# Seven common PSUM banks instead of six, three of them open to maxima, and one bank instead of two for the value products, in a planned transformer kernel on one core

## What was changed

The common banks go from six to seven and the value banks from two to one, eight in all as before. The planner lets maxima run three ahead of their reductions instead of two; exponentials still three. All weights of the planner's choice are other numbers. No step is added, taken out or changed: what changes is the order of the steps, the bank that each is given, and the waits that follow from both.

```
--- before.py
+++ after.py
@@ -223,16 +223,16 @@
 LOADED = {"w_ada": 0., "w_mod": 3., "trig": 4., "mask": 6., "setup": 9., "late": 13.}
 LINK = {"pe": .35, "act": .22, "dve": .2, "pool": .15, "sp": 0.}
 TABLE = {"exp": 1, "l1_exp": 1, "router_exp": 1, "gate": 1, "expert_h": 2, "gate_h": 2, "mlp_h": 3}
-BANKS, MAX_BANKS, EXP_BANKS, PV_BANKS = 6, 2, 3, 2
-TABLE_LOAD, TABLE_KEPT = 1.3, -130.721
+BANKS, MAX_BANKS, EXP_BANKS, PV_BANKS = 7, 3, 3, 1
+TABLE_LOAD, TABLE_KEPT = 1.3, -143.9017
 RUN_OF = {("mlp_h", 0): True, ("mlp_h", FC - 1): False, ("gate_h", None): True, ("expert_h", 2 * E - 1): False}
-EAGER = {"chain": 0.4005, "rows": 0.2561, "max": 0.1002, "exp": 0.0224, "pv": -0.1116, "tables": 0.2095}
-URGE = ((0.635, 0.099, -0.344, -0.066, 0.264, 0.027, -0.328, -2.376),
-        (0.276, -0.005, 0.402, -0.008, 0.043, -0.252, -1.471, -2.1),
-        (0.516, -0.105, 0.134, -0.258, -0.122, -0.513, -0.978, -2.158),
-        (0.083, -0.07, 0.727, -0.128, -0.447, -0.731, -1.578, -1.504))
+EAGER = {"chain": 0.401623, "rows": 0.078331, "max": 0.046568, "exp": 0.072625, "pv": -0.094903, "tables": 0.309366}
+URGE = ((1.14777, 0.54963, 0.02607, -0.20371, 0.65226, 0.1905, -0.51354, -1.64901),
+        (0.83414, 0.38134, 0.10194, 0.02618, 0.33597, -0.23151, -1.24135, -2.54377),
+        (1.11704, 0.17833, 0.83493, -0.0091, 0.31672, -0.50394, -1.44288, -2.18922),
+        (0.5763, 0.15579, 0.53244, -0.03143, 0.08132, -0.7983, -1.56974, -2.08605))
 CLOSING, CORE_PHASE = ("attn_out", "mlp_add", "l1_add"), {0: 0, 1: 1, 2: 4, 3: 5, 4: 6}
-FAIR, CAP = 0.00245, 63.2916
+FAIR, CAP = 0.0019057, 84.77266
 
 
 class Order:
```

## Where the time went without the edit

| | |
|---|---|
| median of 3 runs | 981.49 us (980.85 to 984.12) |
| the profiled execution | 981.84 us |
| its span, first to last instruction | 980.0 us |
| mean granted TensorE clock | 0.970 |
| TensorE busy (matmuls) | 919.4 us, 94% |
| VectorE busy | 707.8 us, 72% |
| ScalarE busy | 559.4 us, 57% |
| GpSimd busy | 145.1 us, 15% |

### One profiled run, no edit

The page is one execution under the profiler, slowest core; times in us unless marked ns, Lnnn a source line. Parts: engine busy times, 40 slices in busy tenths (PEclk is TensorE's granted clock), DMA queues, the critical chain, the costliest instruction groups (busy, mean ns, idle before and its releaser), DMA issues.

```text
span 980.0 us, 15448 instructions
## 1 busy us (share of the span) xinstructions
PE 919.4 (94%) x4986; PEld 397.1 (41%) x4986; DVE 707.8 (72%) x1933; ACT 559.4 (57%) x1036; POOL 145.1 (15%) x388
## 2 busy tenths in 40 slices
PE   3958999999999999999999999998999999999998
PEld 3622434433434444454444443333334333334443
DVE  5688898788888857552454556797988899886742
ACT  5023555664655667674437362574667677676673
POOL 1013000302011121110111120001212111022210
PEclk9777999999999999999999998998999999999999
DMA  8040320222011121100202033012032204014201
GB/s 310 33 129 2 85 61 26 67 77 74 16 55 50 58 78 35 34 7 1 65 4 63 7 115 85 7 65 67 23 115 76 65 2 123 15 34 105 68 14 33
DMA packets 66323, 57.49 MB, mean 59 GB/s; under 512 B 19407, under 2 KB 63427, under 8 KB 65988
## 3 DMA queue, kind: packets, MB, share of 16 engines
q1 hardware_dynamic: 64996, 54.73, 19.5%
q10 hardware_dynamic: 1248, 1.77, 0.5%
HBM read 31.01 MB, written 24.49 MB: 57 GB/s over the span
## 4 chain that ended last, share of the span: by engine, by line
PE 84%; DVE 6%; ACT 3%; issue 3%; DMA 2%; SPq 1%; POOL 0%; ACTq 0%; DVEq 0%; POOLq 0%
PE pv_bank L1540 16%; PE bank L1495 12%; PE bank L1518 11%; PE bank L1520 6%; PE bank L1522 4%; PE bank L1599 3%; PE bank L1646 3%; PE bank L1633 3%; PE bank L1651 3%; PE bank L1600 3%; PE bank L1498 2%; PE bank L1506 2%; PE bank L1565 2%; PE bank L1548 2%; PE bank L1468 2%
## 5 line engine op out<-in xcount | busy, mean ns | idle before, releaser
L1019 ACT ACTIVATE pr<-bank 128x512 f32<-128x512 f32 (+1 forms) x704 | 378.5, 598 | 194.8 <-PE bank L1520 103.0
L1271 DVE CUSTOM_DVE_ANT_0 bank<-bank,mask_q 128x512 f32<-128x512 f32 x256 | 171.3, 709 | 25.6 <-PE bank L1495 24.1
L1495 PE MATMUL bank<-ks,qs 97*128 97x512 bf16 x512 | 178.1, 391 | 12.2 <-issue 6.6
L1274 DVE TENSOR_REDUCE mx<-bank 128x1 f32<-128x512 f32 x256 | 163.4, 683 | 31.5 <-PE bank L1495 30.4
L1518 PE MATMUL bank<-qs,ks 103*128 103x512 bf16 x512 | 181.3, 385 | 1.3 <-DVE mx L1271 0.5
L1540 PE MATMUL pv_bank<-pr,va 128*32 128x512 f32 x1024 | 137.5, 608 | 1.1 <-ACT pr L1019 1.1
L1276 DVE TENSOR_REDUCE mx<-bank 128x4 f32<-128x308 f32 x192 | 83.7, 470 | 26.0 <-PE bank L1498 24.6
L1495 PEld LDWEIGHTS bank<-ks,qs 97*128 97x128 bf16 x512 | 43.9, 98 | 135.1 <-ACT pr L1019 28.1
L1520 PE MATMUL bank<-mask_k,identb 128*128 128x512 bf16 x256 | 98.1, 383 | 0.0
L915 POOL CAST mp<-mx 128x16 bf16<-128x16 f32 x80 | 16.0, 200 | 511.0 <-DVE mx L1271 203.0
L1518 PEld LDWEIGHTS bank<-qs,ks 103*128 103x128 bf16 x512 | 49.6, 98 | 71.8 <-ACT pr L1019 8.9
(11 more groups left out here) (219 smaller groups left out, 1197.6 us busy)
## 6 DMA issues: line engine op xcount, KB each, us to landing
qs<-q_parts SPq DMA_DIRECT2D x40, 384.0 KB, 4.6
q_parts<-xn SPq DMA_DIRECT2D x20, 384.0 KB, 2.6
ks<-k_parts SPq DMA_DIRECT2D x64, 96.0 KB, 3.7
q_parts<-xn SPq DMA_DIRECT2D x20, 256.0 KB, 2.2
k_parts<-u SPq DMA_DIRECT2D x8, 384.0 KB, 2.4
q_parts<-u SPq DMA_DIRECT2D x20, 128.0 KB, 2.1
qs<-mrow SPq DMA_DIRECT2D x160, 6.0 KB
late<-late_w SPq DMA_DIRECT2D x1, 2432.0 KB, 13.6
```

The lines of the kernel that those rows point to most:

```text
L1019: act.activation(pr[0:K, 4 * (group % NSLOT) + t % 4, :], bank(k)[0:K, :], ACT.Exp, scale=SCALE).then_inc(act_done, 1)
L1271: dve.tensor_tensor_reduce(b[:, :], b[:, :], mask_q[:, qb, :], 1.0, -3e38, ALU.add, ALU.max, dst[:, qb, g, e:e + 1]).then_inc(dve_done, 1)
L1274: dve.tensor_reduce(dst[:, qb, g, e:e + 1], b[:, :], AX.X, ALU.max).then_inc(dve_done, 1)
L1495: ins = pe.matmul(b[:, :], qs[s][0:R, g, qb * P:(qb + 1) * P], ks[s][0:R, e, g, :], start=True, stop=True)
```

## Expected

TensorE was taken as the bound, busy 919.4 of 980.0 us. From 981.84 us: -6 for banks, 0 for maxima, +3 for the value bank, -6 for the order, so -9, or 973 us; range 957 to 993.

## On the chip

The edit saved 1.0% of the run time.

The changed kernel takes 970.86 us (median of 4 executions, 968.68 to 973.68); the kernel before 981.38 (4 executions, 980.85 to 984.12). The ratio is 0.9896, 95% interval 0.9871 to 0.9920: 10.5 us or 1.1% faster. I had forecast 973, with 957 to 993 around it. The profiled execution took 973.68 us, the slowest of the four, with a span of 971.8.

A forecast was written before the change was run, and what follows sets the result against it.

The forecast's parts named there:

- the 27.1 us of visible stops: TensorE's idle time after 125 us, out of 60.6 in all; what an order of steps can reach.
- an idle time near 50: Sign of being right: TensorE's idle time falls from 60.6 us to near 50, mostly between 375 and 750.
- an idle time that grows before 125: Sign of being wrong: TensorE's idle time grows in the stretch before 125 us.
- Part 1: Seventh common bank: TensorE waits less for banks that VectorE or ScalarE still reads; 6 us gained.
- the bounds of 1.8 and 54.7: Line 1495: 1.8 us of matmul idle time put down to reductions; 54.7 us of weight-load waits for activations and reductions.
- Part 2: Maxima three ahead in unmasked self-attention, where VectorE waits 30.4 us; hidden by VectorE's slack, costed at nothing.
- Part 3: Single value bank: a half's first exponential must follow the copy of the half ahead; 3 us lost.
- Two borders without cover: Of 39 borders between halves, two where TensorE lacks other work during value step and copy (1.60 us each); 3 us.
- Part 4: New weights reorder hundreds of steps; one stop like TensorE's 2.66 us key wait at 669.80, plus 3.2 of clock: 6 us gained.
- No change: Rival: TensorE never short of banks, the order's gain and the value bank's cost cancel; 981 us, chance 0.19.
- slower by the value bank: Rival: half of 24 cross-attention borders find TensorE without other work; 995 us, chance 0.21.
- Nearly all stops filled: Rival: the new order fills nearly all of TensorE's 27.1 us of stops; 955 us, chance 0.10.

The follow-up runs named there:

- the second execution: The changed kernel without any edit, run again and profiled: 970.18 us (4 executions), ratio 0.9869 to the kernel before; profiled span 964.2 us.
- six and one: The changed kernel's order kept, banks given again as six common and one value bank: 978.52 us, ratio 0.9980; repeated, 978.71 us, 0.9988.

## Review

### Why the prediction was right

**The bound: right; the time within reach: wrong.** TensorE still is the bound, and nothing of its work went. But I let an order reach only the 27.1 us of visible stops and the clock, and named an idle time near 50 as the sign of being right. It stayed at about 61. What was gained lies in stops below the 0.16 us that a record's tail covers, which I had named and given no price, and in the clock. The place was right for the bank's part: 4 to 5 of its 7 us come between 375 and 750. One sign of being wrong did show, an idle time that grows before 125: 35.0 us against 33.6, but 33.4 in the second execution, so it is scatter.

**Part 1, the seventh bank, 6 us: right in size, in part by luck.** Measured 6.8 by the medians, 5.9 by the ratios, 7.3 by time x clock (954.4 - 947.1); the seventh bank alone, without the second value bank in its place, 7.7 by the medians and 7.9 by time x clock. One reason given holds: waits of weight loads lie mostly under a value step. The other, that TensorE's own idle time is what costs, doesn't: with six common banks TensorE has 60.6 us of idle time and with seven about 61, and the whole difference is in its busy time (917.0 against about 911). Nothing between the bounds of 1.8 and 54.7 led to 6. The loads' waits first: those of line 1495 wait less for activations (8.3 us in 17 waits, where the earlier trace rows has 28.1 in 46), but those of line 1518 wait more, and with a bank fewer nearly the same:

```profile
PEld bank L1518 <- ACT pr L1019: 39.5, 52, 0.8
```

```profile
PEld bank L1527 <- ACT pr L1028: 36.3, 52, 0.8
```

The first is the changed kernel, the second its order on six common banks, which is 6 us slower with 3 us less of this wait. 0.8 us is the length that a value step covers (0.84 idle between loads). So this row counts neighbours of value steps, not want of banks. All idle time ahead of the loads of line 1495 together does follow the banks within the new order. First seven common banks, then six:

```profile
L1495 PEld LDWEIGHTS bank<-ks,qs 97*128 97x128 bf16 x512 | 47.3, 99 | 98.8 <-issue 29.6
```

```profile
L1504 PEld LDWEIGHTS bank<-ks,qs 97*128 97x128 bf16 x512 | 46.9, 99 | 104.5 <-issue 27.0
```

98.8 and 104.5 us, and 116.7 with five (98.4 in the second execution of the changed kernel, 104.5 and 105.8 with six and one): 5.7 us more for the first bank taken, 12.2 for the next. Between kernels of different orders this row says nothing: the old order has 135.1.

What I weighed against the gain, from the Trainium skill ("TensorE: Matmul & The Clock Gate", section "HAM oscillation — how this bites in real kernels"), that PSUM double-buffering gave another kernel, already warm, nothing more, doesn't carry over to this one: 6.8 us here, and 29.4 for the bank before it. The advice of the Trainium skill ("Perfetto Trace Analysis", section "Matmul Optimizations") to leverage all eight banks is nearer. The runs agree and add something: the eighth bank was in use before, but as a second value bank it was worth little.

**Part 2, the third maximum, nothing: open.** The one run that takes it back also draws another order (1071.65), so it says nothing of the limit.

**Part 3, one value bank, +3 us: too high.** In the finished order it costs 0.6 us, 1.4 at most. "Two borders without cover" was the step that failed: ScalarE's idle time ahead of copies rose by 33 us and TensorE found other work. The mechanism (copies follow at once, ScalarE waits, TensorE's new wait doesn't bite) was as written. What the narrower choice costs while an order is being searched isn't shown.

**Part 4, the order, -6 us: about right with part 3, for a wrong reason.** Parts 3 and 4 together were -3. The new order on the old banks is 3.5 us faster by the medians (977.67 against 981.21), 0.44% by the ratio. But the row I took it from was wrong. The long stop ahead of line 1495 didn't go; it is there at another place (this time the profile names nothing that it waited for):

```profile
686.87 1.01 PE L1495 MATMUL bank<-ks,qs 97*128 97x512 bf16 x2 [2.40 <-issue]
```

The half of it that I priced as clock isn't the order's either. In this execution the clock is 0.54 for 7 us behind the stop. In the second one the same stop is there, 2.49 us ahead of 684.59, and the clock behind it stays at 1.00:

```profile
684.00:691.00 7.00, 6.41 (x37) 2.60 (x38) 5.44 (x9) 2.37 (x4) 0.00 (x0) 1.00 0.23 70
```

And by time x clock the new order without its bank is no better than the old (954.4 against 954.0 in the same job). Its 3.8 us of mean time are the clock's: 23.6 us lost against 27.8. Whether the order causes that isn't settled. For it speaks that on six or seven common banks it lost less than the kernel before each time they ran together: 23.6 and 23.9 against 27.8, 22.6 against 25.5, 24.4 against 26.0. Against it, that the kernel before itself moves by 2 us from one set to the next, and that no run shows a cause. That `TABLE_KEPT` and `CAP` are inert was right: with their old values the new plan is the same step for step.

**The sum.** -9 forecast, -10.5 measured: 7 to 8 us by the seventh bank, 0 to 1 back for the value bank, about 3 from fewer or shorter falls of the clock. By terms: -6 was -8, +3 was about +1, -6 was -3. The errors, -2, -2 and +3, all but cancel, and that the sum came within 2 us is luck in that measure. The range's lower end, 957, also leaves out its own other terms: with 24 us by the order and -3 by the rest it would be 955.

**The rivals.** "No change" fell with the result (0.9871 to 0.9920), "slower by the value bank" with it too, and for the value bank by itself with the run on six and one and its repeat. "Nearly all stops filled" fell with the idle time, which stayed at 61 us. That it might not have been faster at all had a real ground that I named too weakly: with the old weights the same bank counts give 1104.95.

### What to carry to other kernels

A fixed order run again with other resources separates what a resource gives from what a new order gives; changing a planner's constants one at a time doesn't, since nearly every one draws another order (10 to 13% here for a bank count or a limit, 2% for weights moved by 0.002 us). When PSUM banks are handed out by use, count in how much of the time each is open: a bank reserved for one kind of step can be worth less than the same bank in the common pool, and each bank less costs more than the one before (6.8, then 29.4 us). A busy share of 94% and an idle time that doesn't move can hide 7 us: start times of the same instructions under one order show them. Before a difference of 2 or 3 us is explained, look at the granted clock of every execution.

### What the runs showed that I had not expected

- Executions of one kernel differ by the clock: eight of the changed kernel lie between 966.05 and 973.68 us, and the profiled ones at both ends differ by 6.9 us of clock in 7.6. The order of instructions was the same in both. What decides when the clock falls isn't shown.
- A trace can lack matmul records, and all of one line: 27 of line 1520 here, in both profiles of the changed kernel, 25 to 31 in three other kernels. The weight loads were complete. A missing record leaves only what its neighbours' tails don't cover, some 0.05 us, as idle time.
- The first bank taken from the order before, six to five, costs 24.6 us though its matmuls of line 1495 showed only 1.8 us of waits for reductions. With five, its idle time is 68.5 us where it had 60.6. Idle time at TensorE now is no measure of what a bank less would cost, and most of the cost doesn't show as idle time afterwards either.
